# Order of the first loads and folds in a transformer layer on eight cores

### Which function is being tuned?

```python
q = (x @ Wq.T).reshape(b, s, NH, D_Q).transpose(0, 2, 1, 3)          # D_Q = 128 plain + 64 rotary
ckv = x @ Wkva.T
compressed_kv, k_pe = ckv[..., :64], ckv[..., 64:]
kv = (_rms_norm(compressed_kv, kv_a_norm_weight) @ Wkvb.T).reshape(b, s, NH, 256).transpose(0, 2, 1, 3)
k_nope, v = kv[..., :128], kv[..., 128:]
# rotary turn of q_pe and k_pe by cos and sin
scores = einsum('bhqd,bhkd->bhqk', q_full, k_full) * SCALE            # causal
out = einsum('bhqk,bhkd->bhqd', softmax(scores), v).reshape(b, s, NH * 128) @ Wo.T
x = layernorm(x + out)
x = layernorm(x + silu_gated_ffn(x))
```

### What does the change do?

The weights of pair 1 are loaded ahead of `xw`. TensorE folds pair 1 right behind pair 0, with two dummies behind each fold, and both ahead of the wait for `xw`; the fold of pair 1 no longer stands between the queries of pair 0 and the fold of pair 2. ScalarE and VectorE take the parts of both folds ahead of their work on `xw`, and GpSimd splits the rotary columns of pair 1 ahead of it too.

```diff
             load_a(0)
+            load_a(1)
             sp.dma_start(xw[:, :], xw_in).then_inc(xw_loaded, 16)
-            for s in range(1, A_SLOTS):
+            for s in range(2, A_SLOTS):
                 load_a(s)
...
             fold_a(0)
             keep_busy(2, t_ps[0])
+            fold_a(1)
+            keep_busy(2, t_ps[0])
             pe.wait_ge(xw_loaded, 16)
...
             queries(0)
-            fold_a(1)
             fold_a(2)
...
+            fold_hi(0)
+            fold_hi(1)
             act.wait_ge(xw_loaded, 16)
             copy(xt_hi[:, 0, :], xt[:, 0, :]).then_inc(xt_hi_ready[0], 1)
-            fold_hi(0)
...
             q_parts(0)
-            fold_hi(1)
             fold_hi(2)
...
+            fold_lo(0)
+            fold_lo(1)
             dve.wait_ge(xt_hi_ready[0], 1)
             low(xt_lo[:, 0, :], xt[:, 0, :], xt_hi[:, 0, :]).then_inc(xt_lo_ready[0], 1)
-            fold_lo(0)
...
             q_low(0)
-            fold_lo(1)
             fold_lo(2)
...
             rope_parts(0)
+            rope_parts(1)
             pool.wait_ge(xw_loaded, 16)
...
-            rope_parts(1)
             rope_parts(2)
```

### Where does the old version spend its time?

One profiled execution on the slowest core, in us unless ns is written; L12 is line 12 of the kernel. 1 busy time (PEld: TensorE's weight loads), 2 busy tenths in 40 slices (PEclk: granted clock), 3 DMA queues, 4 the chain that ended last, 5 costly groups with the idle time before them and its releaser, 6 DMA issues.

```text
span 82.2 us, 1742 instructions; the slowest of 8 cores (81.0 to 82.2 us)
## 1 busy us (share of the span) xinstructions
PE 75.5 (92%) x589; PEld 66.7 (81%) x589; DVE 50.5 (61%) x181; ACT 43.6 (53%) x148; POOL 40.6 (49%) x78
## 2 busy tenths in 40 slices
PE   4994999999999999999999999999999999999900
PEld 4993899996978969889797975989877899999800
DVE  3410764747838867878696996424445387993660
ACT  3201454785898796987989896310306127332000
POOL 5051698070499275191613418962089999100220
PEclk9999999999999999999999999999999999999996
DMA  0899999899972974029050700071000000000011
GB/s 0 280 185 267 307 279 324 319 340 285 259 293 21 309 242 145 0 35 372 13 155 0 263 0 0 0 211 52 0 0 0 0 0 0 0 0 4 8 64 64
DMA packets 3755, 10.47 MB, mean 127 GB/s; under 512 B 417, under 2 KB 674, under 8 KB 3746
## 3 DMA queue, kind: packets, MB, share of 16 engines
q1 hardware_dynamic: 3744, 10.36, 41.0%
q10 hardware_dynamic: 2, 0.00, 0.0%
HBM read 10.09 MB, written 0.26 MB: 126 GB/s over the span
## 4 chain that ended last, share of the span: by engine, by line
PE 81%; DMA 8%; DVE 3%; issue 2%; POOLq 1%; POOL 1%; ACT 1%; SPq 0%
DMA xw<-xw_dram 8%; PE t_ps L341 8%; PE o_ps L356 6%; PE b_ps L366 6%; PE q_ps L271 6%; PE q_ps L272 5%; PE q_ps L273 5%; PE s_ps L330 4%; PE s_ps L271 4%; PE s_ps L272 3%; PE s_ps L273 3%; PE o_ps L271 2%; PE a_ps L287 2%; PE b_ps L297 2%; PE o_ps L273 2%
## 5 line engine op out<-in xcount | busy, mean ns | idle before, releaser
L884 POOL TENSOR_SCALAR prob<-prob,rrow 128x128 f32<-128x128 f32 (+1 forms) x32 | 13.1, 426 | 19.0 <-DVE rrow L700 18.9
L554 ACT ACTIVATE prob<-prob,nmax 128x128 f32<-128x128 f32 (+1 forms) x32 | 14.2, 446 | 3.9 <-DVE nmax L693 3.9
L693 DVE CUSTOM_DVE_ANT_0 prob<-s_ps,mask 128x128 f32<-128x128 f32 (+1 forms) x32 | 9.8, 354 | 1.8 <-PE s_ps L273 1.8
L872 POOL TENSOR_TENSOR ff_lo<-ff_raw,ff_hi 128x512 fp32r<-128x512 f32 x7 | 9.0, 1289 | 0.6
L903 POOL TENSOR_TENSOR rstd<-vareps,mhalf 128x1 f32<-128x1 f32 x4 | 2.2, 550 | 12.7 <-DVE vareps L724 12.7
L271 PE MATMUL q_ps<-xt_hi,a_hi 128*128 128x256 f32 x28 | 8.0, 285 | 0.1
L272 PE MATMUL q_ps<-xt_lo,a_hi 128*128 128x256 f32 x28 | 7.9, 282 | 0.0
L273 PE MATMUL q_ps<-xt_hi,a_lo 128*128 128x256 f32 x28 | 7.9, 281 | 0.0
L341 PE MATMUL t_ps<-ident,prob 128*128 128x128 f32 x48 | 7.0, 282 | 0.0
L341 PEld LDWEIGHTS t_ps<-ident,prob 128*128 128x128 f32 x48 | 5.1, 140 | 1.6 <-issue 1.6
L330 PE MATMUL s_ps<-kt,q 128*128 128x128 f32 x32 | 6.2, 275 | 0.0
(11 more groups left out here) (191 smaller groups left out, 232.9 us busy)
## 6 DMA issues: line engine op xcount, KB each, us to landing
wa_raw<-wa_dram SPq DMA_DIRECT2D x8, 448.0 KB, 8.1
ff_raw<-wff_dram SPq DMA_DIRECT2D x6, 512.0 KB, 4.9
wb_raw<-wb_dram SPq DMA_DIRECT2D x8, 320.0 KB, 4.5
xw<-xw_dram SPq DMA_DIRECT2D x1, 384.0 KB, 6.6
x_tok<-x_dram SPq DMA_DIRECT2D x1, 256.0 KB, 5.5
out_dram<-y SPq DMA_DIRECT2D x2, 128.0 KB, 1.7
line<-line_dram ACTq DMA_DIRECT2D x1, 0.8 KB
```

The costliest lines, as they stand in the source:

```text
L554: last = nc.scalar.activation(prob[:, i, h, cols], prob[:, i, h, cols], ACT.Exp, bias=nmax[:, i, h, t:t + 1], scale=-1.0, accum_out=rowsum ...
L693: last = nc.vector.tensor_tensor_reduce(out=prob[:, i, h, cols], in0=s_ps[h][:, cols], in1=mask[:, (1 - t) * P:2 * P], scale=-SCALE, scala ...
L872: return nc.gpsimd.tensor_tensor(to, of, high.bitcast(F32), ALU.subtract)
L884: last = nc.gpsimd.tensor_scalar(prob[:, i, h, cols], prob[:, i, h, cols], rrow[:, i, h, t:t + 1], 1.0, ALU.mult, ALU.mult)
```

### How fast was the old version?

| | |
|---|---|
| three timed runs, us | 83.47, 84.75, 85.2; median 84.75 |
| profiled execution, us | 84.07, span of its slowest core 82.2 |
| spans of the eight cores | 81.0 to 82.2 us |
| granted TensorE clock, mean of each core | 0.986 to 1.000 |
| TensorE matmul busy, share of the span | 75.5 us, 92% |
| VectorE, ScalarE, GpSimd busy | 50.5, 43.6, 40.6 us |
| median of weight loads of one pair (448 KB), issue to landing | 8.1 us |
| load of `xw` (384 KB), issue to landing | 6.6 us |

### What was expected?

The kernel was taken as bound by the DMA queue until the input lands, then by TensorE. Input +1.6 us, fold -0.84 and gap -0.08 gave +0.7 us, so 85.4 us, between 84.0 and 86.8.

### What happened to the run time?

The kernel now needs 2.0% more time.

The changed kernel takes 85.38 us (median of 4: 85.25, 85.32, 85.43, 86.42), the kernel before 84.91 us beside it (83.47 to 85.2). Compared on the executions of each kernel that lie within 1.5% of its own fastest, the ratio is 1.0199, 95% interval 1.0155 to 1.0242: slower by 1.6 to 1.7 us. The medians lie only 0.5 us apart. Of 23 executions of the kernel before whose cores are on record, 11 have one core or more that ends 1.3 us or more behind the others, and the comparison leaves most of these out; all four executions of the changed kernel have such a core, and three of them are counted. What such a core is turns out to be the subject of this case.

A forecast was written before the change was run, and what follows sets the result against it.

The forecast's parts named there:

- the predicted step: Whole kernel: later input, less the hidden fold and the closed gap, makes +0.7 us, to 85.4 us.
- The input was to land 1.6 us later: DMA queue at the start: 448 KB ahead of the input delays its landing 1.6 us, to near 9.4 us.
- The fold was to leave the path: TensorE chain of waits: the fold of the second weights is hidden before the input lands, -0.84 us.
- the gap before the first query to close: TensorE between the end of line 418, 8.99, and the first query, 9.07: this gap goes, -0.08 us.
- The second weights were to land near 8.0: DMA queue at the start: the second weights come about 3 us behind the first, near 8.0 us.
- their fold and dummies to end with the input's landing at 9.4: TensorE before the input: second fold and two dummies end near 9.4 us, no later than the input.
- The dummies were to cost nothing: TensorE behind the second fold: two dummies, 0.48 us, are over by the input's landing and add no time.
- The rival by which the fold parts of the other engines delay the input's split: Input 2.6 us later, pair 1's rotary split and fold parts before its split: +1.9 us, 86.7 us; slower chance 0.20.

The follow-up runs named there:

- the load order alone: The kernel before with only the weights of pair 1 loaded ahead of the input, folds, dummies and other engines' order as before; 87.49 us, ratio 1.0476.

### Why the change made the kernel slower, and where the prediction was right or wrong

The change costs about 1.7 us (ratio 1.0199), in two parts. About 0.6 us is the load order less the hidden fold, on every core. The larger part, about 1.1 us, is TensorE's clock: in each of the four executions of the changed kernel at least one of the eight cores had fallen to a mean clock of 0.98 and ended at 83.3 to 83.6 us, and the slowest core is the time. In the fourth, at 86.42 us, the slowest was another core, at 84.6 us and a clock shown as full, a late core; two such cores in the profiles of other versions ran at half clock from the start until past 10 us. The cores neither fallen nor late ended at 82.4 at the latest. In the profile core 3 was at half clock from 9 to 12.4 us, right behind a wait of 0.83 us for the input. That waiting is what costs the clock is shown best by the load order alone: 25 of 32 cores fell with two dummies in the wait (ratio 1.0476) and none of 32 with twenty (1.0218). With six or eight dummies behind the second fold, the executions in which every core kept its clock took 84.27 to 84.34 us, 0.6 to 0.8 over such executions of the kernel before. How large the clock's part is depends on what one compares with. The 1.7 us are against the fastest executions of the kernel before, and 12 of the 14 such executions whose cores are on record had no fallen or late core. Over all its 23 executions with cores on record it took 84.34 us in the mean, the changed kernel over its four 85.61; of these 1.3 us the load order and the fold are 0.6, and the rest, as an estimate, is that a core loses its clock, or gains it late, in every execution instead of in 11 of 23.

- The predicted time, 85.4 us, met the median of 85.38, and that was luck in part: the predicted step was +0.7 us, the measured one +1.7. The median of the kernel before that it started from was 84.75 us, and the two executions at 84.75 us whose cores are on record each had late cores; executions without one take 83.4 to 84.2. A start that was too high covered for a term that was missing.
- The input was to land 1.6 us later, by 448 KB at the rate of the stretch: its matmuls start 1.46 us later in the mean of the cores (7.19 to 8.65 us). Right.
- The fold was to leave the path, 0.84, and the gap before the first query to close, 0.08, together 0.92: measured 1.0 us, from 4.52 to 3.50 us between the start of the matmuls on the input and the transposes. Right in the sum; on core 5 the fold gave 0.89, the first query came 0.24 sooner behind the input's matmuls, and a new gap within the queries took 0.11. Loads and fold together make +0.46 us by the traces, and +0.56 us by the mean span of the cores neither fallen nor late (81.39 to 81.95).
- The second weights were to land near 8.0, and their fold and dummies to end with the input's landing at 9.4, so that no wait is left: this is the step that failed. They were there at 6.5 to 7.1 us, about 1.3 us sooner: the estimate took the 3.0 us that the slowest core had between its first two landings, where the other cores had 1.9 to 2.7, and the second weights now took 1.7 to 2.6. The fold and the two dummies ended at 7.9 to 8.5 us, and TensorE waited again for the input, 0.15 to 0.83 us in the profile, on three cores behind another wait of 0.5 to 0.8 us for the second weights.
- The dummies were to cost nothing, and the clock had no place in the sum: from clocks of 1.00 in every stretch of one profile, on cores that had waited up to 1.2 us, the prediction took the clock as safe. It is nearly safe per core (7 of 184 core executions of the kernel before had fallen, 6 more were late), not per execution of eight cores (11 of 23 had one). The loss is worth 1.5 us on the core that has it (83.46 against 81.95 us in the mean).
- The rival by which the fold parts of the other engines delay the input's split did not happen: on core 5 the first query starts 1.00 us behind the matmuls on the input, before it was 1.24.

The Trainium skill, "TensorE: Matmul & The Clock Gate", section "HAM oscillation — how this bites in real kernels", says that a wait for DMA between groups of matmuls can throttle TensorE again, so that the next group starts slow. This case agrees in kind, with waits shorter than those of the page's example: with the load order alone six of the eight profiled cores fell, behind waits of 1.55 to 2.46 us. The same page, Part 1, gives two levels, 1.2 and 2.4 GHz. The trace of core 3 agrees: 0.50 and 1.00, with query matmuls 0.21 and 0.12 us apart.

What stays open: what decides which core falls. Core 3 of the changed kernel fell with a wait of 0.83 us (its weight loads show another of 0.21 ahead of the second fold), core 1 of the same execution kept its clock with waits of 0.52 and 0.66, and core 5 of the kernel before with one of 1.18. Nor is the count of 5 in 32 against 7 in 184 more than a small sample, and that the changed kernel loses fewer clocks with more dummies (3 of 80 core executions fell with six or eight) rests on counts as small. Why some cores stayed at half clock twice as long as others, and why some rise late, was seen and not taken apart.

### What carries over to other kernels?

When work is moved in front of a load, ask what fills TensorE's new wait, and measure it against the landing times of all cores in the trace: a fold that fits in the gap still leaves a gap. Dummies in the wait kept the clock where the wait was long (0 of 32 cores fell instead of 25); in waits of under 1 us six or eight of them did not lower the median here, 85.7 and 85.6 us against 85.4. On eight cores count the clock of every core in every execution, not the mean or the profiled one: an event with a few per cent of chance per core is an event of half the executions. And count how often each kernel has the event before comparing times, since a comparison of the fastest executions can hold it on one side and not on the other: here the medians lay 0.5 us apart, the fastest executions 1.7, and those without such a core, with six or eight dummies behind the second fold, 0.6 to 0.8.

### What did the runs show of the hardware that was not expected?

- The clock column can say 1.00 on a core that runs at half speed from the start. In the changed kernel with eight dummies core 5 took 1.97 and 1.80 us for folds that took 1.00 and 1.10 us on core 1, at a shown clock of 1.00. The kernel before without the dummies behind the first fold has the same on core 0 (the slowest, 82.4 us), whose query matmuls run 0.21 us apart from 8.9 to 10.4 us and 0.12 behind that:

```profile
5.18 1.80 PE L287 MATMUL a_ps<-wa_raw 128*128 128x64 f32 x8
6.78 2.08 PE L417 MATMUL t_ps<-xw 128*128 128x128 f32 x8
...
10.15 0.41 PE L272 MATMUL q_ps<-xt_lo,a_hi 128*128 128x256 f32 x1
...
10.80 0.28 PE L273 MATMUL q_ps<-xt_hi,a_lo 128*128 128x256 f32 x1
```

  The spacing of like matmuls tells the clock where the column does not.
- The length of a wait did not decide alone whether the clock fell. A core of the changed kernel fell behind a wait of 0.83 us, and a core of the kernel before kept its clock behind one of 1.18 us; with the load order alone the cores of one execution kept it up to 1.45 us and fell from 1.55 us on.
